# Layer 3's self attention with its query and key products between the two score sets, and semaphores cleared in the next stage

## The diff under test

In the own part the query and key products of block n+1 are issued between block n's two score sets; ScalarE copies the query product to a new tile `q32`, and GpSimd applies scale and bias from it in four operations of 128 columns. ScalarE scales the keys before its second exponential, and the value product moves ahead of the transposes of the maxima. The semaphore `y_used` goes; its waits are on `r_ready`. A stage's semaphores are cleared by GpSimd at the head of the next stage's block, with no barrier of their own.

```diff
     def __exit__(self, *a):
         ended = self.ctx.__exit__(*a)
-        core = self.core
-        core.spent += self.sems
-        if len(core.spent) > 90:
-            self.nc.clear_and_free_semaphores(core.spent)
-            self.nc.all_engine_barrier()
-            core.spent = []
+        self.core.spent += self.sems
         return ended
...
     def block(self):
+        core = self.core
+        if core.spent:
+            self.nc.clear_and_free_semaphores(core.spent)
+            core.spent = []
         return self.ctx.enter_context(self.nc.Block())
...
# GpSimd
+            def own_query(b):
+                since(pool, q_copied, b)
+                since(pool, t_ready[0], b - 4)
+                for c in range(SLOTS16):
+                    ins = pool.tensor_scalar(qx[b % 4][:, c, :], q32[:, c % KD, :], own_rows[:, c // KD:c // KD + 1],
+                                             bqm[:, c:c + 1], ALU.mult, ALU.add)
+                ins.then_inc(q_stored, 1)
...
                     root(n - 3)
+                if own(n + 1):
+                    own_query(n + 1)
+                if own(n - 3):
                     store(n - 3)
...
# TensorE
                 if live(n - 2):
                     attend(n - 2)
+                if own(n + 1):
+                    queries(n + 1)
+                    keys(n + 1)
                 before_second(n)
                 scores(n, 1)
                 if crossed(n - 3):
                     turn_normal(n - 3)
-                if live(n + 1):
+                if crossed(n + 1):
                     queries(n + 1)
-                if own(n + 1):
-                    keys(n + 1)
                 if live(n - 2):
                     turn_output(n - 2)
+                if own(n + 1):
+                    value(n + 1)
                 if live(n):
                     maxima(n)
...
-                if own(n + 1):
-                    value(n + 1)
...
# ScalarE
+            def copy_query(b):
+                since(act, q_ready, b)
+                since(act, q_stored, b - 1)
+                act.copy(q32[:], pq[:, 0:KD, :]).then_inc(q_copied, 1)
...
-                if crossed(n + 1):
+                if own(n + 1):
+                    copy_query(n + 1)
+                if live(n + 1):
                     key(n + 1)
                 if live(n - 1):
                     exponentials(n - 1, 0)
                 if crossed(n - 3):
                     copy_normal(n - 3)
-                if live(n + 1):
+                if crossed(n + 1):
                     query(n + 1)
                 if own(n + 1):
-                    key(n + 1)
+                    value(n + 1)
                 if own(n - 3):
                     turn_back(n - 3)
...
```

More of the change, by code:

```diff
@@ L1992, in attention16 @@
                 v32 = s.sb("v32", [P, D])
+            if p.moved:
+                q32 = s.sb("q32", [P, KD, P])
             if p.penalty is not None:
@@ L2029, in attention16 @@
         q_summed, k_summed = s.sem("q_summed"), s.sem("k_summed")
-        q_stored, k_stored = s.sem("q_stored"), s.sem("k_stored")
+        q_copied, q_stored, k_stored = s.sem("q_copied"), s.sem("q_stored"), s.sem("k_stored")
         v_copied = s.sem("v_copied")
@@ L2041, in attention16 @@
         back_ready, oT_ready = s.sem("back_ready"), s.sem("oT_ready")
-        y_ready, y_used = s.sem("y_ready"), s.sem("y_used")
+        y_ready = s.sem("y_ready")
         xres_ready = s.sem("xres_ready")
@@ L2095, in _ @@
                 p.early.wait(pool)
+                if p.moved:
+                    pool.wait_ge(biases_ready, 1)
             pool.wait_ge(v_cleared, len(V))
@@ L2119, in residual @@
             def residual(b):
-                since_crossed(pool, y_used, b - 1)
+                since(pool, r_ready, b - 1)
                 since(pool, x_stored, b - NB)
@@ L2184, in value @@
                     since(pe, oT_ready, b - 3)
-                    since(pe, y_used, b - 4)
+                    since(pe, r_ready, b - 4)
                 else:
-                    since(pe, q_stored, b)
+                    since(pe, q_copied, b)
                 for k in range(KD):
@@ L2198, in queries @@
                     return
-                since(pe, q_stored, b - 1)
                 if part(b).own:
+                    since(pe, q_copied, b - 1)
                     since(pe, v_copied, b - 1)
                 else:
+                    since(pe, q_copied, min(b, OWN) - 1)
+                    since(pe, q_stored, b - 1)
                     since(pe, v_copied, min(b, OWN) - 1)
@@ L2273, in turn_normal @@
                 since_crossed(pe, oT_ready, b - 1)
-                since_crossed(pe, y_used, b - 1)
+                since(pe, r_ready, b - 1)
                 if rope:
@@ L2398, in query @@
                 since(act, t_ready[0], b - 4)
+                if not rope:
+                    since(act, q_stored, b - 1)
                 src = q32 if rope else pq
                 for i in range(PAIR):
[L2401 to L2407, removed]
+                    ins = act.activation(qx[b % 4][:, KD * i:KD * (i + 1), :], src[:, 0:KD, :], ACT.Copy,
+                                         scale=own_rows[:, i:i + 1])
                 ins.then_inc(q_stored, 1)
@@ L2549, in spread @@
                 dve.wait_ge(r_ready, b + 1)
-                if crossed(b):
-                    dve.sem_inc(y_used, 1)
                 dve.bn_stats(stats[:], r[:]).then_inc(stats_ready, 1)
```

## The computation

```python
def _L3_attn_ref(hidden_states, Wq, bq, Wk, bk, Wv, bv, Wg, bg):
    g = jax.nn.sigmoid(hidden_states @ Wg + bg)
    ...
    log_pen = jnp.log(jnp.maximum(penalties, 1e-32))
    q = split_heads(hidden_states @ Wq + bq)
    k = split_heads(hidden_states @ Wk + bk)
    v = split_heads(hidden_states @ Wv + bv)
    scores = jnp.einsum('bhqd,bhkd->bhqk', q, k) / np.sqrt(HEAD_DIM)
    scores = scores + log_pen[:, None, :, :]
    probs = jax.nn.softmax(scores, axis=-1)
    ctx = jnp.einsum('bhqk,bhkd->bhqd', probs, v)
    return ctx.transpose(0, 2, 1, 3).reshape(b, s, h)
...
x = _layernorm(x + _L3_attn_ref(x, ...), axis=-1)
x = _layernorm(x + _L3_xattn_ref(x, ctx_1024, ctx_1024, ...), axis=-1)
```

## The kernel as it stood

| what | measured |
|---|---|
| time, median of three runs | 2711.71 us |
| the profiled execution's own time, its span | 2710.03 us, 2708.2 us |
| granted TensorE clock, whole execution | 0.934 |
| busy in the span: TensorE, VectorE, ScalarE, GpSimd | 86%, 49%, 34%, 24% |
| layer 3's attentions: first product of the own part, last copy of the crossed part | 2060.53 us, 2331.84 us |
| own part, 2075 to 2182 us: busy TensorE, VectorE, ScalarE, GpSimd | 85.20, 83.07, 74.85, 34.24 of 107.00 us |
| granted clock there | 1.00 |
| second score set of two successive own turns starts | 2112.29 us, 2121.37 us |

### Profiler output for the unedited kernel

How to read it: one execution, slowest core, us unless ns; L and a number is a source line. 1 busy time by engine, 2 the same in 40 slices (tenths; PEclk the granted TensorE clock), 3 DMA queues, 4 the chain that set the end, 5 groups by cost and what they waited for, 6 DMA issues and landing times. The chain is left out here.

```text
span 2708.2 us, 49313 instructions
## 1 busy us (share of the span) xinstructions
PE 2336.9 (86%) x18650; PEld 1839.1 (68%) x18657; DVE 1315.9 (49%) x2823; ACT 908.5 (34%) x1585; POOL 659.4 (24%) x1024
## 2 busy tenths in 40 slices
PE   8879999668899899899979997976987779499992
PEld 4647777434588655799958885744866668399992
DVE  3556666676457531112147763654135777611114
ACT  2133333564245311011122223531325667222223
POOL 1722222240223200122211111211321332133332
PEclk9889999889999899999989997987997999799996
DMA  7400000100020000588810003012630000289994
GB/s 282 169 1 1 0 0 1 32 1 0 24 65 2 32 0 0 189 313 310 312 53 0 0 0 94 2 50 63 173 82 4 2 2 3 94 273 325 325 327 144
DMA packets 163418, 254.06 MB, mean 94 GB/s; under 512 B 17600, under 2 KB 124224, under 8 KB 163008
## 3 DMA queue, kind: packets, MB, share of 16 engines
q1 hardware_dynamic: 154048, 230.89, 24.8%
q0 software_dynamic: 9216, 21.06, 2.9%
HBM read 220.26 MB, written 31.13 MB: 93 GB/s over the span
## 5 line engine op out<-in xcount | busy, mean ns | idle before, releaser
L3470 PE MATMUL te_pU<-te_xsT,te_wu 128*128 128x128 f32 x1952 | 236.0, 278 | 1.5 <-DVE te_xsT L3550 1.5
L3470 PEld LDWEIGHTS te_pU<-te_xsT,te_wu 128*128 128x128 f32 x1952 | 233.5, 195 | 5.3 <-issue 2.3
L3491 PE MATMUL te_pY<-te_wd,te_hT 128*128 128x256 f32 x976 | 220.8, 379 | 0.0
L3491 PEld LDWEIGHTS te_pY<-te_wd,te_hT 128*128 128x128 f32 x976 | 180.7, 190 | 22.0
L1236 PE MATMUL x_pB<-early,x_xlT 128*128 128x384 f32 x384 | 137.2, 502 | 4.6 <-DVE x_qn L1463 3.0
L3511 ACT ACTIVATE te_hT<-te_pU 128x512 f32<-128x512 f32 x78 | 46.6, 597 | 243.0 <-PE te_pU L3470 243.0
L2505 DVE TENSOR_REDUCE x_mx<-x_pR 128x8 f32<-128x1024 f32 x64 | 78.5, 1226 | 81.8 <-PE x_pR L2226 81.8
L3509 ACT ACTIVATE te_sg<-te_pG 128x512 f32<-128x512 f32 x44 | 26.3, 597 | 250.4 <-PE te_pG L3470 250.4
L3529 DVE COPY te_ys<-te_pY 128x256 f32<-128x256 f32 x61 | 25.9, 425 | 162.8 <-PE te_pY L3491 162.8
L1236 PEld LDWEIGHTS x_pB<-early,x_xlT 128*128 128x128 f32 x384 | 70.9, 195 | 47.6 <-issue 5.4
L3524 DVE TENSOR_TENSOR te_hT<-te_pU,te_sg 128x512 f32<-128x512 f32 x44 | 30.4, 692 | 149.7 <-ACT te_sg L3509 149.7
(11 more groups left out here) (661 smaller groups left out, 5672.8 us busy)
## 6 DMA issues: line engine op xcount, KB each, us to landing
te_wu<-in_L_ffn_w_upT SPq DMA_DIRECT2D x39, 1024.0 KB, 5.6
te_wd<-in_L_ffn_w_downT SPq DMA_DIRECT2D x39, 1024.0 KB, 5.7
te_wu<-in_L_ffn_up SPq DMA_DIRECT2D x22, 1024.0 KB, 4.9
te_wg<-in_L_ffn_gate SPq DMA_DIRECT2D x22, 1024.0 KB, 6.9
te_wd<-in_L_ffn_down SPq DMA_DIRECT2D x22, 1024.0 KB, 7.6
moe_first<-in_L_ffn_W SPq DMA_DIRECT2D x8, 1024.0 KB, 8.6
xs_slots<-zeros SPq DMA_DIRECT2D x1, 5120.0 KB, 15.9
ys_slots<-zeros SPq DMA_DIRECT2D x1, 5120.0 KB, 28.7
```

What stands on the lines that cost most here:

```text
L3470: ins = pe.matmul(out[g][:, m, :], w[:, k, bass.ts(PER * g + m, P)], xsT[:, k, :], start=(k == 0), stop=(k == KD - 1))
L3491: ins = pe.matmul(pY[u][:, 0, :], hT[:, k, :], wd[u][:, k, :], start=(k == 0), stop=(k == KH - 1))
```

## Forecast, written ahead of the run

The prediction took layer 3's self attention turn of 9.08 us to be bound by a ring of dependent steps, with no engine full. 2712 - 10 for the turns - 7 for the barriers gives 2695 us, range 2684 to 2708.

## Measured

The kernel needs nearly the same time, 0.31% less.

| | median, us | runs | ratio to before, 95% interval |
|---|---|---|---|
| before | 2708.85 | 2707.72 to 2713.37 (6) | |
| changed kernel | 2701.12 | 2698.52 to 2703.52 (6) | 0.9969 [0.9958, 0.9981] |
| changed kernel, a second set beside the last experiment | 2695.78 | 2693.1 to 2696.77 (5) | 0.9950 [0.9936, 0.9964] |

The kernel is faster, by 7.7 us in the first set of runs and by 12.6 us in the second, whose kernel before stood at 2708.33 us. The two sets differ in the clock that TensorE was granted, as a mean over an execution: 0.932 to 0.934 in the first and 0.935 to 0.937 in the second. In the executions of the kernel before for which it is listed, it was 0.932 to 0.935. At the same mean clock the kernel before took 2707.5 to 2712.9 us and the changed one 2698.5 to 2700.0 (0.934), or 2706.3 to 2710.0 and 2695.6 to 2695.8 (0.935).

A forecast was written before the change was run, and what follows sets the result against it.

The forecast's parts named there:

- TensorE's wait for the keys: Layer 3's self attention: TensorE idles 1.54 us until keys are stored; products ahead of the second score set remove this.
- The new ring: Self attention turn through second score set, second maximum, maxima's transposes and put-in, first set, weighted sums, products: about 8.4 us.
- GpSimd's four scalings as the risk: Self attention: estimated 0.6 us each, 2.4 in all, just in time; at 1.14 us each, about 2720 us; slower 0.08.
- the 1.51 us taken off ScalarE: Self attention turn: query scaling of 1.51 us leaves ScalarE, replaced there by a 0.37 us copy.
- The barriers: All-engine barriers after batch clears at some four stage exits; removing them was to save about 7 us.
- one exit: Where a barrier stood, 2.3 us passed from ScalarE's last copy to VectorE's first operation; elsewhere about 0.3 us.
- The sum: Whole kernel: 2712 - 10 - 7 gives 2695 us, range 2684 to 2708; faster 0.78, same 0.14, slower 0.08.

The follow-up runs named there:

- the last experiment: The whole change without the clears at the heads of four stages, their semaphores cleared one or two stages later; 2691.44 us, ratio 0.9935.
- the semaphore part alone: The kernel before with only the batch clear and barrier at exits replaced by clears at the next block's head; 2701.54 us against 2709.70, ratio 0.9967.
- the attention part alone: The whole change with the batch clear and its barrier back at exits and no clears at block heads; 2701.59 us against 2709.70, ratio 0.9976.

## Review

### Why the prediction was right in direction and high in its terms

The main cause of the measured gain (7.7 and 12.6 us in two sets of runs) is two things in different places: four all-engine barriers less, which took 6.3 us off VectorE's idle time at stage exits, and 15 turns of layer 3's self attention at 8.77 instead of 9.08 us, 4.6 us. About 2 us of it is given back by the clears at the heads of stages. These add up to 8.9 us, between the two medians. The two sets are 5 us apart, and the one with the larger gain had the higher mean granted clock (0.935 to 0.937 against 0.932 to 0.934; the kernel before 0.932 to 0.935). In the profiled executions 2 us more came from a granted clock that did not fall back to 1.2 GHz in the first turns of layer 3's self attention. It did not fall back there with the semaphore part alone or with the attention part alone either; why is not shown.

- **TensorE's wait for the keys goes: right.** Its 1.54 us ahead of the transposes back is gone in every settled turn.
- **The new ring gives 8.4 us a turn, about 10 us in all: mis-sized.** Measured were 8.77 us and 4.6 us. The step that failed is the weighted sums' place in the ring: the forecast went from the maxima put in through the first score set straight to the weighted sums. But the weighted sums of a block also wait for VectorE to weigh half 0 (1.22 us) and then to divide the block before by its sums (0.67 us with the reciprocal). VectorE does both after it has put the maxima in, and that takes 0.4 to 0.5 us longer than the score set beside it. With the division ahead of the maxima put in, and nothing else changed, the turn fell to 8.53 us, near the 8.4 us forecast, although TensorE's wait ahead of the first score set grew from 0.92 to 1.18 us.
- **GpSimd's four scalings as the risk: harmless, and of no use either.** Estimated at 0.6 us each, they took 0.456 us each, and the last ended 2.1 us before it was needed. With the scaling back on ScalarE, and the products where the change put them, a settled turn took the same 8.77 us and the kernel 2700.0 us. The forecast counted the 1.51 us taken off ScalarE among the reasons of the gain; in the settled turn that was not one.
- **The barriers give about 7 us: nearly right.** VectorE's idle time at the four exits fell from 11.99 to 5.68 us. The forecast went by one exit, where it fell by 2.0 us; at another it fell by 2.1, at the other two by 1.1 and 1.2 us. What the forecast left out is the price of clearing in every stage: GpSimd starts its work later, and where a stage begins with GpSimd's work, the others wait. Ahead of the first statistics of layer 0's cross attention the wait rose from 5.42 to 5.67 us, ahead of the mixer's first store from 4.61 to 5.11 us, ahead of the mask from 1.29 to 1.85 us, and at the start of layer 1's experts the pause of all engines grew from 0.68 to 1.38 us. With the clear left out at the heads of the first three of these stages and of layer 2's cross attention, the first two waits were back at 5.42 and 4.61 us, and the third at 1.54.
- **The sum.** Forecast 2695 us, in a range of 2684 to 2708; measured 2701.12 and, in a second set, 2695.78. That the second lies so near the forecast is luck: the forecast set out from 2712 us, 3.7 us above that set's kernel before (2708.33), and the gain there was 12.6 us and not 17. The semaphore part alone took 2701.54 us and the attention part alone 2701.59 (before 2709.70 beside them), each with a higher mean clock (0.934 to 0.937) than the kernel before (0.932 to 0.935), so these two gains of 8 us do not simply add.

### What to carry to other kernels

When work is moved out of a ring, write down every wait of every step of the new ring before adding it up: the weighted sums here had a second wait, on a division in the queue of another engine, and half of the gain forecast for the turns hung on it. A busy engine's work that is taken away is worth nothing where that engine already waits before its next step; find that idle time first. Bookkeeping put at the head of a stage is free only on an engine whose first work nobody waits for.

### What the runs showed of the hardware

An exit with a clear of over 90 semaphores and a barrier cost 1.1 to 2.1 us of VectorE's idle time at the four exits (at one of them 2.3 us passed from last copy to first operation, 0.35 us without), and clearing at the head of a stage, without a barrier, lengthened the wait for GpSimd's first work by 0.25 to 0.7 us.

GpSimd's power of 128 values took 0.55 us in the turns of the cross attention and 1.46 us in those of the self attention, where it runs beside VectorE's weighing. These are the changed kernel's VectorE and GpSimd in one own turn, and the power in a crossed turn:

```profile
2105.99 0.72 POOL L2118 TENSOR_TENSOR a_V<-a_v,early 128x256 f32<-128x256 f32 x1
2107.00 1.22 DVE L2537 TENSOR_TENSOR a_Pr<-a_Pr,early 128x1024 f32<-128x1024 f32 x1
2107.16 1.46 POOL L2143 TENSOR_TENSOR a_rstd<-a_ve,mhalf 128x1 f32<-128x1 f32 x1 [0.45 <-DVE a_ve L2573]
...
2229.86 0.55 POOL L2143 TENSOR_TENSOR a_rstd<-a_ve,mhalf 128x1 f32<-128x1 f32 x1 [1.42 <-DVE a_ve L2573]
```

The power began 0.16 us after the weighing and ended 0.4 us after it. The Trainium skill, page "SBUF — State Buffer", section "SBUF: two separate sides", says that VectorE and GpSimd share one pair of ports, which whoever starts first holds for the whole instruction while the other blocks, and that a VectorE operation with two SBUF inputs is one of those that hold it, against a GpSimd operation that reads SBUF. By that rule the trace agrees: 1.46 us beside the weighing against 0.55 us without it. No run here took the weighing away from beside the power. But with the division ahead of the maxima put in, the weighing that began at 2119.86 came to lie beside GpSimd's sum of the values (`a_V`), which takes 0.72 us in the changed kernel, where VectorE's row maximum runs beside it:

```profile
2119.93 1.73 POOL L2118 TENSOR_TENSOR a_V<-a_v,early 128x256 f32<-128x256 f32 x1
```

The same sum took 1.73 us there. So a second GpSimd operation grew by about 1 us when it began 0.07 us after a weighing had begun.
